# Gate logits from the attention output instead of the normalised rows, in a one-core decoder layer

## The edit

The gate product is linear in x2 = (y2 - mean) * rstd, and y2 = cross / sum + x1 + bias. So the logits are made from four parts: the gate part of the cross output (eight more columns in `m_x`), x1 times the gate weights, a constant from the biases, and minus the mean times the sum of the gate weights; the deviation scales the whole. The flip, the copy and the gate product of x2 go. `prepare` gets products that make the new columns and constants, VectorE gets three operations on 112 x 8 values a batch, and one split on each of ScalarE and VectorE moves from the attention loops to the expert stage.

```diff
--- before.py
+++ after.py
@@ -91,11 +91,15 @@
         wqk_s = sb("wqk_s", [P, DC, D])
         wvT = sb("wvT", [P, DC, D])
         a_x = sb("a_x", [P, DC, D])
-        m_x = sb("m_x", [P, DC, D])
+        m_x = sb("m_x", [P, DC, D + E])
         c_x = sb("c_x", [P, DC])
         b_x = sb("b_x", [S, D])
         gwT = sb("gwT", [P, DC, E])
         gb = sb("gb", [S, E])
+        gw_out = sb("gw_out", [P, DC, E])
+        gw_sum = sb("gw_sum", [S, E])
+        b_gate = sb("b_gate", [1, E])
+        part_logit = sb("part_logit", [S, 2, E])
 
         spare = w_all[:, (4 * E + AHEAD - 3) * QW:].rearrange("p (n c d) -> p n c d", n=6, c=DC)
         raw_wv, raw_wo, raw_wq, raw_wk, raw_xv = (spare[:, n] for n in range(5))
@@ -107,6 +111,7 @@
         gb_raw = sb("gb_raw", [S, 2, E])
         bq_col = sb("bq_col", [P, DC])
         bv_col = sb("bv_col", [P, DC])
+        bo_col = sb("bo_col", [P, DC])
         bv_wide = sb("bv_wide", [P, DC, S])
         bo_row = sb("bo_row", [1, D])
         slope_c = sb("slope_c", [S, 1])
@@ -118,9 +123,8 @@
         y2 = sb("y2", [S, D])
         x1b = [sb(f"x1b{u}", [S, D]) for u in range(3)]
         x2 = [sb(f"x2_{u}", [S, D]) for u in range(2)]
-        x1T = sb("x1T", [P, DC, S])
+        x1T = [sb(f"x1T{u}", [P, DC, S]) for u in range(2)]
         ccT = sb("ccT", [P, DC, S])
-        x2T = sb("x2T", [P, DC, S])
         pc = sb("pc", [S, SK])
         pcT = sb("pcT", [SP_, KC, S])
 
@@ -202,7 +206,7 @@
             uT_psum uT_ready out1_psum y1_ready y1_bn y1_agg y1_eps y1_rstd x1_ready x1b_ready
             x1T_psum x1T_ready rT_psum rT_ready cT_psum cT0_ready cT1_ready sc2_psum sc2_max pc_ready pc_inv
             pcT_psum pcT_ready ccT_psum ccT_ready out2_psum y2_ready y2_bn y2_agg y2_eps y2_rstd x2_ready x2_stored0 x2_stored1
-            x2T_psum x2T_ready gate_psum logit_ready
+            gates_psum gates_ready raw_ready centred logit_ready
             route route2 hot_ready rank_psum table16_ready table_psum used_ready
             rows_in_ready rows_out_ready spill_in0 spill_in1 spill_in2
             gathered0 gathered1 gathered2 gathered3 gathered4 gathered5 xgT_psum xgT_hi_ready xgT_lo_ready
@@ -241,14 +245,11 @@
             return w_all[:, (i + AHEAD) * QW + at:(i + AHEAD) * QW + at + n]
 
         HIGH_FIRST = [0, 1, 1, 1, 1, 1, 1, 0, 1]
-        HIGH_MIDDLE = [0, 1, 1, 1, 1, 1, 1, 1, 0]
+        HIGH_MIDDLE = [0, 1, 1, 1, 1, 1, 1, 0, 0]
         HIGH_LATE = [1, 0, 1, 0, 1, 0, 1, 0, 0]
         LOW_FIRST = [0, 0, 1, 1, 1, 1, 1, 0, 0]
         LOW_EARLY = [0, 1, 1, 1, 1, 1, 1, 1, 0]
-        LOW_LATE = [3, 1, 2, 1, 2, 1, 2, 1, 0]
-
-        GATE = 512 - B * E
-
+        LOW_LATE = [3, 1, 2, 1, 2, 1, 2, 0, 0]
 
         def height(i):
 
@@ -381,6 +382,7 @@
 
             load("bq_in", bq_col[:, :], bq.rearrange("(c p) -> p c", p=P))
             load("bias_in", bv_col[:, :], bv.rearrange("(c p) -> p c", p=P))
+            load("bias_in", bo_col[:, :], bo.rearrange("(c p) -> p c", p=P))
             load("bias_in", bo_row[:, :], bo.rearrange("(o d) -> o d", o=1))
             load("gate_in", gw_raw[:, :], gate_w)
             load("gate_in", gb_raw[:, 0, :], gate_b.partition_broadcast(S))
@@ -495,10 +497,16 @@
                     copy(b1T[:, :], bank[7][:, D + DC * E:D + DC * E + E * FC]).then_inc(s["gwT_ready"], 1)
                 if n == 5:
                     act.wait_ge(s["bx_psum"], 1)
-                    copy(b_x[:, :], bank[7][0:S, 0:D]).then_inc(s["bx_ready"], 1)
+                    copy(b_x[:, :], bank[7][0:S, 0:D])
+                    copy(gw_sum[:, :], bank[7][0:S, D:D + E], -1.0)
+                    copy(gw_out[:, :, :], bank[7][:, D + E:D + E + DC * E].rearrange("p (c d) -> p c d", c=DC)).then_inc(s["bx_ready"], 1)
+                if n == 6:
+                    act.wait_ge(s["gates_psum"], 1)
+                    copy(m_x[:, :, D:D + E], bank[7][:, 0:DC * E].rearrange("p (c d) -> p c d", c=DC))
+                    copy(b_gate[:, :], bank[7][0:1, DC * E:DC * E + E]).then_inc(s["gates_ready"], 1)
                 if n == 7:
                     act.wait_ge(s["m_psum"], 1)
-                    copy(m_x[:, :, :], bank[6][:, :].rearrange("p (c d) -> p c d", c=DC)).then_inc(s["m_ready"], 1)
+                    copy(m_x[:, :, 0:D], bank[6][:, :].rearrange("p (c d) -> p c d", c=DC)).then_inc(s["m_ready"], 1)
 
             def copy_xT(k):
                 act.wait_ge(s["xT_psum"], k + 1)
@@ -506,15 +514,11 @@
 
             def copy_x1T(k):
                 act.wait_ge(s["x1T_psum"], k + 1)
-                copy(x1T[:, :, :], cols2(1)).then_inc(s["x1T_ready"], 1)
+                copy(x1T[k % 2][:, :, :], cols2(1)).then_inc(s["x1T_ready"], 1)
 
             def copy_cT(k):
                 act.wait_ge(s["cT_psum"], k + 1)
                 copy(cT[:, 0, :], bank[6][:, 0:SK]).then_inc(s["cT0_ready"], 1)
-
-            def copy_x2T(k):
-                act.wait_ge(s["x2T_psum"], k + 1)
-                copy(x2T[:, :, :], bank[1][:, 256:256 + DC * S].rearrange("p (c n) -> p c n", c=DC)).then_inc(s["x2T_ready"], 1)
 
             def copy_rT(n):
 
@@ -567,10 +571,7 @@
                 if n + 1 < B:
                     copy_x1T(n + 1)
                     copy_cT(n + 1)
-                if n >= 2:
-                    copy_x2T(n - 2)
                 split_hi(HIGH_LATE[n])
-            copy_x2T(B - 1)
             split_hi(3)
 
 
@@ -603,7 +604,7 @@
                 if i + 1 < ALWAYS:
                     rows_hi(i + 1)
                 relu_half(i, e, 1)
-                if i == 1:
+                if i in (1, 2):
                     split_hi(1)
             with ExitStack() as deeper:
                 for i in range(ALWAYS, COLS):
@@ -684,7 +685,7 @@
 
             def prepare(n):
                 if n == 1:
-                    dve.wait_ge(s["bias_in"], 16 * 2)
+                    dve.wait_ge(s["bias_in"], 16 * 3)
                     dve.tensor_copy(bv_wide[:, :, :], bv_col[:, :].unsqueeze(2).to_broadcast([P, DC, S])).then_inc(s["wide_ready"], 1)
                     dve.wait_ge(s["gate_in"], 16 * 3)
                     dve.tensor_tensor(gb[:, :], gb_raw[:, 0, :], gb_raw[:, 1, :], ALU.add).then_inc(s["gb_ready"], 1)
@@ -750,14 +751,25 @@
                                              ALU.mult, ALU.add).then_inc(s["y2_ready"], 1)
                     ln_mean(2, y2[:, :], S, n - 1)
                     ln_merge(2, S, n - 1)
+                    dve.wait_ge(s["y2_agg"], n)
+                    dve.scalar_tensor_tensor(part_logit[:, 0, :], gw_sum[:, :], st[0:S, 17:18], bank[5][0:S, D + E:D + 2 * E],
+                                             ALU.mult, ALU.add).then_inc(s["centred"], 1)
+                    dve.wait_ge(s["centred"], n)
+                    dve.scalar_tensor_tensor(part_logit[:, 1, :], bank[5][0:S, D:D + E], st[0:S, 5:6], part_logit[:, 0, :],
+                                             ALU.mult, ALU.add).then_inc(s["raw_ready"], 1)
                 if n + 1 < B:
                     copy_cT(n + 1)
                 if n < B:
                     split_lo(LOW_EARLY[n])
                 if n >= 1:
+                    if n == 1:
+                        dve.wait_ge(s["gb_ready"], 1)
+                    dve.wait_ge(s["raw_ready"], n)
+                    dve.wait_ge(s["y2_rstd"], n)
+                    dve.scalar_tensor_tensor(logit[:, n - 1, :], part_logit[:, 1, :], st[0:S, 18:19], gb[:, :],
+                                             ALU.mult, ALU.add).then_inc(s["logit_ready"], 1)
                     if n >= 3:
                         dve.wait_ge(s[f"x2_stored{(n - 1) % 2}"], 16 * ((n - 1) // 2))
-                        dve.wait_ge(s["x2T_psum"], n - 2)
                     ln_apply(2, x2[(n - 1) % 2][:, :], y2[:, :], S, n - 1).then_inc(s["x2_ready"], 1)
                 split_lo(LOW_LATE[n])
 
@@ -782,10 +794,7 @@
             top = room(B)
             hot = room(B, E)
             pick = room(B)
-            dve.wait_ge(s["gate_psum"], B)
-            dve.wait_ge(s["gb_ready"], 1)
-            need(do(dve.tensor_tensor(logit[:, :, :], bank[0][0:S, GATE:512].rearrange("p (b e) -> p b e", e=E),
-                                      rows(gb[:, :], B), ALU.add)))
+            dve.wait_ge(s["logit_ready"], B)
             need(do(dve.tensor_reduce(top, logit[:, :, :], AX.X, ALU.max)))
             need(do(dve.tensor_tensor(hot, logit[:, :, :], cols(top, E), ALU.is_equal)))
             need(do(dve.tensor_tensor(hot, hot, rows(back, B), ALU.mult)))
@@ -923,7 +932,7 @@
                     rows_lo(i + 1)
                 split_hidden(i, 2)
                 split_hidden(i, 3)
-                if i < 4:
+                if i < 5:
                     split_lo(1)
             for i in range(ALWAYS - 2, ALWAYS):
                 residual(i)
@@ -997,12 +1006,27 @@
                 if n == 5:
                     pe.wait_ge(s["gwT_ready"], 1)
                     pe.wait_ge(s["wide_ready"], 1)
-                    pe.wait_ge(s["bias_in"], 16 * 2)
```

(50 more changed lines are left out.)

## The program it belongs to

```python
x = layernorm(x + self_attention(x))            # 8 batches of 112 tokens, width 256, causal, ALiBi
x = layernorm(x + cross_attention(ctx, ctx, x)) # 375 context rows per batch
x = layernorm(x + ffn(x))

def cross_attention(k, v, q):                   # Wk, Wv, bv, Wq, bq, Wo, bo
    kp = k @ Wk.T
    vp = v @ Wv.T + bv
    qp = q @ Wq.T + bq
    probs = softmax(qp @ kp.T / 16)
    return (probs @ vp) @ Wo.T + bo

def ffn(x):                                     # 8 experts, 256 -> 1024 -> 256
    top = argmax(x @ gate_w.T + gate_b + expert_bias)
    out = 0
    for e in range(8):
        y = relu(x @ w1[e] + b1[e]) @ w2[e] + b2[e]
        out = out + (top == e) * y
    return out

def layernorm(x):
    return (x - mean(x)) / sqrt(var(x) + 1e-5)
```

## The kernel as it stood

| | |
|---|---|
| median time | 188.32 us |
| profiled execution | 186.29 us, span 184.6 us |
| PE busy | 154.9 us (84%) |
| DVE busy | 126.9 us (69%) |
| ACT busy | 97.1 us (53%) |
| POOL busy | 70.5 us (38%) |
| PE busy in 66.50 to 73.00 us (second loop) | 6.50 us |
| PE busy in 98.50 to 111.00 us (end of attention, routing) | 3.74 us, granted clock 0.68 to 104.00, then 0.50 |
| PE busy in 122.00 to 140.00 us (experts) | 18.00 us |

### Profiler output for the unedited kernel

One profiled execution on the slowest core, in us unless ns is written; L12 is line 12 of the kernel. 1 busy time (PEld: TensorE's weight loads), 2 busy tenths in 40 slices (PEclk: granted clock), 3 DMA queues, 4 the chain that ended last, 5 costly groups with the idle time before them and its releaser, 6 DMA issues. The chain is left out here.

```text
span 184.6 us, 4115 instructions
## 1 busy us (share of the span) xinstructions
PE 154.9 (84%) x1474; PEld 136.7 (74%) x1474; DVE 126.9 (69%) x345; ACT 97.1 (53%) x260; POOL 70.5 (38%) x112
## 2 busy tenths in 40 slices
PE   6699979998799899898884418689999999999920
PEld 6588857886788698696672318689999999899920
DVE  0205786676998977866966397399988887877730
ACT  2256656577778977975940600865445534344300
POOL 4292133343513351352031007711564554344352
PEclk9999999999999999999998556999999999999985
DMA  4999999389459697599610001320213961000000
GB/s 135 307 299 327 374 261 224 122 275 381 160 141 267 192 261 248 175 279 313 246 45 28 25 0 30 90 56 4 57 29 143 379 246 54 32 5 21 14 18 17
DMA packets 17258, 28.98 MB, mean 157 GB/s; under 512 B 1696, under 2 KB 13240, under 8 KB 16849
## 3 DMA queue, kind: packets, MB, share of 16 engines
q1 hardware_dynamic: 15280, 25.88, 45.6%
q0 software_dynamic: 1280, 2.25, 4.3%
q10 hardware_dynamic: 672, 0.52, 1.0%
HBM read 23.66 MB, written 2.17 MB: 140 GB/s over the span
## 5 line engine op out<-in xcount | busy, mean ns | idle before, releaser
L682 DVE TENSOR_TENSOR w_all<-w_all 128x1024 bf16<-128x1024 f32 x32 | 39.1, 1238 | 0.0
L349 POOL TENSOR_TENSOR st<-st 112x1 f32<-112x1 f32 (+2 forms) x27 | 9.9, 368 | 69.6 <-DVE st L662 69.6
L590 ACT ACTIVATE work<-bank,b1T 128x128 f32<-128x128 f32 (+1 forms) x88 | 23.8, 358 | 24.1 <-PE bank L1184 24.1
L456 ACT ACTIVATE w_all<-w_all 128x1024 f16<-128x1024 f32 x32 | 33.3, 1054 | 0.3 <-DVE w_all L682 0.3
L1182 PE MATMUL bank<-work,w_all 128*128 128x128 f16 (+1 forms) x176 | 26.4, 212 | 2.1 <-DVE work L882 2.1
L456 ACT ACTIVATE work<-bank 128x224 f32<-128x224 f32 (+3 forms) x43 | 16.2, 378 | 22.2 <-PE bank L956 15.8
L1184 PE MATMUL bank<-work,w_all 128*128 128x128 f16 (+1 forms) x176 | 26.4, 212 | 0.0
L1183 PE MATMUL bank<-work,w_all 128*128 128x128 bf16 (+1 forms) x176 | 26.4, 212 | 0.0
L1199 PE MATMUL bank<-w_all,work 128*128 128x256 f16 (+1 forms) x88 | 24.1, 273 | 0.0
L1200 PE MATMUL bank<-w_all,work 128*128 128x256 f16 (+1 forms) x88 | 24.0, 273 | 0.0
L1201 PE MATMUL bank<-w_all,work 128*128 128x256 bf16 (+1 forms) x88 | 24.0, 273 | 0.0
(11 more groups left out here) (167 smaller groups left out, 316.7 us busy)
## 6 DMA issues: line engine op xcount, KB each, us to landing
w_all<-in_L_ffn_w SPq DMA_DIRECT2D x32, 512.0 KB, 10.4
w_all<-w_all SPq DMA_DIRECT2D x3, 1024.0 KB, 6.1
work<-in_ctx SPq DMA_DIRECT2D x8, 375.0 KB
x_rows<-x SPq DMA_DIRECT2D x8, 112.0 KB, 9.6
work<-in_x SPq DMA_DIRECT2D x1, 448.0 KB, 9.2
work<-in_x SPq DMA_DIRECT2D x1, 336.0 KB, 5.5
wqk_s<-in_L_attn_W_qk ACTq DMA_DIRECT2D x1, 256.0 KB, 3.7
w_all<-in_L_xattn_Wq SPq DMA_DIRECT2D x1, 256.0 KB, 6.1
```

What stands on the lines that cost most here:

```text
L456: return act.activation(dst, src, ACT.Copy, scale=scale)
L590: last = act.activation(hid[:, c * P:c * P + height(i)], bank[h][:, k * P:k * P + height(i)], ACT.Relu, bias=bias)
L682: dve.tensor_tensor(low(i // 4, i % 4, 0, QW), raw(i, 0, QW), high(i // 4, i % 4, 0, QW), ALU.subtract).then_inc(s["lo_ready"], 1)
```

## A guess before measuring

TensorE, in fixed order with hardly a gap, was taken to bound the second attention loop, then one serial chain after the last batch. Terms -2.3 + 0.15 + 2.6 = +0.45 us gave 188.8 us, range 187.3 to 190.3.

## Timing with the edit

Slower: a run takes 2.6% more time than it did.

The changed kernel takes 191.3 us (median of 5 runs, 190.16 to 195.03), the kernel before 187.74 us (median of 5 runs, 186.87 to 188.55). The ratio is 1.0259, 95% interval 1.0203 to 1.0315: slower. The ratio leaves out runs in a slower state of the chip, which the medians keep. The profiled execution took 190.16 us against 186.29, 3.87 us more.

A forecast was written before the change was run, and what follows sets the result against it.

The forecast's parts named there:

- no change: Whole kernel: a time within 0.5% of the kernel before, chance 0.45, against faster 0.20 and slower 0.35.
- the preparation: Fifth and sixth steps of the first attention loop: 28 added short TensorE passes lengthen the loop in full, +2.6 us.
- the end of the attention: Chain from last normalisation to routing: about 2.3 us gained; last output product ends later, perhaps 0.15 us, with a split moved away.
- the second loop: Second attention loop: ScalarE copy and flip passes go, bias passes and three tiny VectorE operations come; counted as zero.
- the moved splits: Expert stage: one more pair of splits, expected to be hidden under TensorE, with nothing added to the sum.
- one way to a slower time: Short passes cost full busy share and VectorE's new operations delay the loop's copies: about 190.4 us; slower had chance 0.35.

## Afterwards

### Why the prediction was wrong

The forecast was 188.8 us, within 187.3 to 190.3, with no change as the likeliest case. The changed kernel took 191.3 us against 187.74, 2.6% slower. What the sum priced held: the preparation and the end of the attention. What failed is what it put at zero, the second loop (+1.18 us) and the moved splits (+0.53 us), and the granted clock, which it did not have at all (+1.4 us between the two traces).

The main cause of the slowdown is the preparation, the products that make the new gate columns and constants: 28 short TensorE passes in two steps of the first attention loop, 2.51 us. The kernel before with these passes alone, their results unused, took 190.04 us against 187.39, and its trace is 2.51 us longer between the fifth flip of probabilities and the first cross-attention output product, the same as in the changed kernel. With the passes left out of the changed kernel that stretch is back at 23.29 us, against 23.28 before.

- **Preparation, forecast +2.6 us: right.** Measured +2.51. Its reasoning held too: nothing but preparation stands between the flip and the context product, so added passes lengthen the loop in full, and nothing later absorbed the delay.
- **End of the attention, forecast -2.3 + 0.15 us: right.** The flip, copy, gate product and addition of the last batch are gone, and from the last output product to the first routing reduction it takes 4.69 us instead of 6.83, 2.14 less. In the terms of the forecast, from the last addition to the reduction it takes 2.74 us instead of 5.07 (-2.33), and the addition comes 1.95 us after its product instead of 1.76 (+0.19). The forecast let the moved split pay for part of that delay; with the splits put back the stretch is 4.69 us again, so moving it away gained nothing there. The gain is real and smaller than the preparation.
- **Second loop, counted as zero: wrong, +1.18 us.** The forecast set the TensorE passes that go against those that come, and took VectorE's three new operations as free. Of the seven intervals from one output product to the next, the second to the fifth grow by 0.02 to 0.09 us each, and the sixth shrinks by 0.71 us, 0.52 of it a wait for context rows that is gone. But the first takes 6.37 us instead of 5.52: the gate product of a batch used to come two steps later, so there was none at this step, and now it stands there with the bias product. The last takes 5.14 instead of 4.34, and there VectorE comes last: it reaches the row maximum 0.54 us after TensorE has finished the scores, where it waited for them before, and the flip of the probabilities waits for what follows from it. In the step before, its addition had started 1.87 us after the output product instead of 1.13, behind the bias and gate passes, and its three new operations of 0.22 to 0.23 us followed. With the passes placed ahead of the output product the flip was nearly as late (1.93 us behind the scores instead of 1.98), and only 0.32 us came back up to the routing. No run had the passes without VectorE's operations, so their shares are read from traces.
- **The moved pair of splits, expected to be hidden under TensorE: wrong, +0.53 us.** The VectorE split in the fifth expert step delays the rows of the next product; TensorE waits for VectorE (0.36 us of idle time in the trace), and one step takes 6.17 us. With only the lists of splits put back that step took 5.63 us and the kernel 189.33 us against 187.39 for the kernel before.
- **The clock was not in the sum at all: +1.4 us in the profiled execution.** TensorE ran at 1.2 GHz from 26.5 to 29.9 us in the changed kernel, ahead of anything the change adds to its queue (GpSimd has one small bias load more by then). Both kernels have 1.04 us of TensorE work from 24 to 26 us, and the kernel before keeps 2.4 GHz. Two traces of the changed kernel have the stretch, and so have its variants without the preparation and with the gate passes moved; the kernel before with the preparation added and both variants of the changed kernel with the old lists of splits do not have it. Of eleven runs of the changed kernel none had a mean clock above 0.942; of eighteen of the kernel before seven had 0.947 or more. That the change makes such stretches more frequent is therefore likely; by what means stays open. Nor is the clock the larger part of the slowdown: in runs with a mean clock of 0.938 to 0.942 the changed kernel took 189.36 to 191.31 us and the kernel before 186.06 to 189.18.

The forecast had named one way to a slower time: each short pass costs its full busy share, and VectorE's new operations delay the loop's copies. The first did not happen, the passes cost 0.09 us each on average. The second did in part, by way of the row maximum at the last step. The three terms that were missing come to 1.18 + 0.53 + 1.4 = 3.1 us. With preparation and the end of the attention (+0.37 together) and 0.4 us at the start of the expert stage, they make the 3.85 us of the traces. The last 0.4 us lie in the first two expert steps, 4.31 and 4.24 us instead of 4.07 and 4.01: in the changed trace TensorE was still at 1.2 GHz when the first one began (granted clock 0.50 from 117 to 118 us, flip of the rows at 117.88), in the trace of the kernel before it was back at 2.4 (1.00 from 115 us, flip at 115.04). The kernel before with the preparation added shows the same, with 4.31 and 4.17.

With the preparation left out of the changed kernel and the old lists of splits put back, the path is 1.05 us shorter than before (154.44 against 155.49 us from the first flip of probabilities to the last flip of gathered rows). That kernel leaves out most of the gate logits, so it is no version to use, and its six runs had a median of 188.36 us against 186.06, four of them at mean clocks of 0.924 to 0.933. On the path the idea pays at the end of the attention, and preparation, second loop and the moved split cost more than it brings; that the shorter path gives a shorter time was not shown.

### What to carry to other kernels

Linear algebra that shortens a tail has a setup price. When the setup stands in the queue of the engine that the loop waits for, count its instructions one by one and add them in full, here 28 passes for 2.51 us, against a tail that one batch alone exposes, here 2.14 us.

Do not close a loop's account with its steady steps. Removing work of an earlier batch and adding work of the present one was nearly even in the middle here and cost at the first and the last step, and a filler that moves from one stage to another has to be priced where it lands.

### What the runs showed of the hardware

The price of a short pass follows its weights' columns. Eight passes with 128 x 128 weights and eight output columns took 37.56 - 36.66 = 0.90 us, 0.112 us each; eight with a single weight column took 37.84 - 37.56 = 0.28 us, 0.035 us each. The Trainium skill, page "TensorE: Matmul & The Clock Gate", section "LDWEIGHTS (loading the stationary operand)", gives the load time as proportional to the columns of the weights and not to the contraction; by its formula 128 columns are estimated at 107 ns. The passes with 128 columns agree with it, at 0.112 us. For a single column it leaves about 1 ns as an estimate, and the single-column passes took 0.035 us.

The bias product, with one row of contraction, has a pause of its own. Timeline of the changed kernel, last but one output product and what follows it:

```profile
96.94 1.05 PE L953 MATMUL bank<-m_x,ccT 128*112 128x264 f32 x4
...
97.92 0.27 PEld L953 LDWEIGHTS bank<-b_gate,ones 1*112 1x112 f32 x2 [0.36 <-issue]
97.92 0.36 PE L953 MATMUL bank<-b_gate,ones 1*112 1x8 f32 x2
...
98.21 0.47 PEld L953 LDWEIGHTS bank<-gwT,x1T 128*112 128x112 f32 x4
98.21 0.56 PE L953 MATMUL bank<-gwT,x1T 128*112 128x8 f32 x4
```

The weight load of two passes with one row is preceded by 0.36 us of idle time that no other engine ends; most of it lies under the output product, which TensorE still works on. The two passes take the place of 0.29 us, nearly as much as the 0.32 us of the four gate passes in the kernel before. The Trainium skill, page "TensorEngine Tiling (Array Packing)", section "Key Properties", states that a change of tiling mode drains TensorE. The idle time would fit that if the one-row product runs in another mode, which no run here shows.

The clock differed between executions with the same TensorE work ahead of it: after 1.04 us of work in 24 to 26 us one fell to 1.2 GHz and the other did not. Each such stretch cost 1.4 to 1.6 us. With the gate passes moved ahead, a second one came at 120 us, while TensorE waited for gathered rows. The Trainium skill, page "TensorE: Matmul & The Clock Gate", section "HAM oscillation — how this bites in real kernels", tells of a kernel that falls back to half the clock when it waits for data between bursts. The stretch at 120 us, after 0.44 us of work in two us, agrees with it; the one at 26.5 us, after 1.04 us of work, came in some executions only.
